# Two exponentials in a row on ScalarE, then their two copies, in an attention and expert kernel

## The chip, the cores and the metric

The kernel runs on one core of one Trainium2 chip. The metric is device time in microseconds (us), the median of several executions. Engines are named as the profile names them: PE is TensorE's matmul and PEld its weight load, DVE is VectorE, ACT is ScalarE, POOL is GpSimd, SP is SyncE, which issues the DMAs.

## The reference

One transformer block over x of 8 batches x 1024 tokens x 256. Cut to what matters:

```
mod = silu(c) @ wmod                       # shifts, scales and gates per batch
h = layernorm(x) * (1 + ca) + sa
q, k, v = h @ w_qkv                        # 16 heads of 64
attn = softmax(q @ k.T * 0.125)            # 1024 x 1024 per head and batch
x = x + ga * (concat(attn @ v) @ w_o)
h = layernorm(x) * (1 + cb) + sb
scores = softmax(h @ router_w + router_b)  # 8 experts, each takes its 512 best tokens
x = x + gb * scatter_add(gate * (relu(toks @ w1 + b1) @ w2 + b2))
```

## The kernel before

The attention phase fills the first 3560 us or so; the experts follow. Attention is one list of 128 groups, g = 16 * batch + t, one for each batch and head t. In a group the 1024 keys are 8 score tiles, j = 0 to 7, each 128 keys x 1024 queries. For each tile

- PE makes the scores in st_ps, of which there are two (tile j uses st_ps[j % 2]): `scores_first` (L1033) and `scores_last` (L1041). `scores_first` of tile j waits for the exponential of tile j - 2.
- ACT takes the exponential, `exp_tile` (L614), from st_ps into prob in fp32 (four buffers), and then copies prob to p_hi in fp16, `phi_tile` (L620; 13 buffers).
- POOL subtracts, `low` (L500): p_lo = prob - p_hi, also fp16. `low(n)` waits for `phi_tile(n)`, and `exp_tile(n)` waits for `low(n - 4)`, which frees its prob buffer.
- PE multiplies by the values one group later, `weighted(g - 1, p)` for p = 0 to 3, two blocks of 128 queries each: 8 matmuls with p_hi (L1066), then 8 with p_lo (L1075). The very first block waits for `phi_tile` 7 of the group before, and each of its 8 p_lo matmuls for the `low` of its tile.

Around this the four engines run, in an order written out by hand in each engine's program, all that the other groups need: the query and key projection of the group after next and of the next (`project`, L996, two halves of 512 tokens), its split by ACT into high parts (`high_q` L580, `high_k` L584) and by DVE into low parts (`lows`, L717 and L719), row maxima of the next group's scores (`max_tile` L1018 on PE, `reduce_max` L734 on DVE, and ACT's `crow` L588 of the negated maxima), values (L1004, L594, L727), the turned heads (`turn_heads` L980 on PE, `heads_turned` L599 on ACT; early in odd groups from 3 on, late in even ones), the output projection (`project_out` L987) and, in groups with t = 9 and 13 from batch 1 on, the turned rows of the next norm (`turn_h2` L965, `h2_turned` L603, two of each). All projections, values, turned tiles and output rows go through one PSUM bank, ms_ps; the next to fill it waits until ACT or DVE have emptied it. `max_tile(g + 1, 0)` waits for `lows(g + 1, 1)`.

POOL takes on more in some groups. After `low` of tile 5 it computes the reciprocal deviations of a layer norm (`mean_and_rstd`, nine small instructions, L480 to L488): in t = 4 for the next batch (`inv_std1`), in t = 6 and 10 for the batch before (`inv_std2`). In t = 5 and 6 it normalises four rows each (L520) between the first five `low`s, and in t = 7, 8, 11 and 12 it does rows of the second norm (L529, L534, L538). `scale_pair` (L508) follows the `low`s of tiles 1 to 4.

Each engine works its list in order, so an instruction that waits holds all behind it on that engine.

Of the kernel before, what the change touches and what calls it, by code (L numbers as in the profile page):

```python
# [60 lines left out]
def attention_phase(nc, k):  # L61
# [18 lines left out]
    def turned_early(g):  # L80
        return (g - 3) // 2 if g % 2 == 1 and g >= 3 else None

    def turned_late(g):
        return (g - 2) // 2 if g % 2 == 0 and g >= 2 else None
# [9 lines left out]
    def values_first(g):  # L94
        b, t = divmod(g, H)
        if 1 <= t <= 12:
            return 4 * b + (t - 1) // 4 + 1, (t - 1) % 4
        if t == 15 and b + 1 < B:
            return 4 * (b + 1), 0
        if t == 0 and b > 0:  # L100
            return 4 * b, 2
        return None

    def values_second(g):
        b, t = divmod(g, H)
        if t == 15 and b + 1 < B:
            return 4 * (b + 1), 1
        if t == 0 and b > 0:
            return 4 * b, 3
        return None  # L110
# [5 lines left out]
    def routed(g):  # L116
        b, t = divmod(g, H)
        return (b - 1, (t - 9) // 4) if b > 0 and t in (9, 13) else None
# [48 lines left out]
    with ExitStack() as ctx:  # L167
# [136 lines left out]
        def half_cols(h):  # L304
            return slice(h * HALF, (h + 1) * HALF)
# [5 lines left out]
        def tail_turn(half):  # L311
            return st_ps[1][:, half_cols(half)]
# [4 lines left out]
        def tail_h2(a, kt):  # L317
            return (max_ps if a == 0 else st_ps[0])[:, half_cols(kt)]
# [10 lines left out]
        def filled(*key):  # L329
            return fill_no[key] + 1  # L330
# [242 lines left out]
        @block.scalar  # L573
        def _(act):
            act.wait_ge(const_ld, 16 * N_CONST)
            nc.scalar.activation(sig_t[:], c_t[:], ACT.Exp, scale=-1.0).then_inc(c_exp, 1)

            def high_q(g, h):
                act.wait_ge(ms_full, filled("P", g, h))
                nc.scalar.activation(q_hh[g % 2][0:N, half_cols(h)], ms_ps[0:N, :], ACT.Copy).then_inc(high_ok, 1)  # L580

            def high_k(g, h):
                act.wait_ge(ms_full, filled("P", g, h))
                nc.scalar.activation(k_hl[g % 2][0:N, half_cols(h)], ms_ps[N:2 * N, :], ACT.Copy).then_inc(high_ok, 1)  # L584

            def crow(g):
                act.wait_ge(crow_mm, g + 1)
                nc.scalar.activation(q_lc[g % 2][N:N + 1, :], max_ps[0:1, :], ACT.Copy).then_inc(crow_ok, 1)  # L588

            def value_high(gi, f):  # L590
                act.wait_ge(ms_full, filled("V", gi, f))
                if gi >= 2:
                    act.wait_ge(pv_mm, 4 * HG * (gi - 1))
                nc.scalar.activation(v_all[gi % 2][:, 2 * f:2 * f + 2, :, 0:N],  # L594
                                     ms_ps[:].rearrange("p (k h n) -> p k h n", k=2, n=N), ACT.Copy).then_inc(vhi_ok, 1)

            def heads_turned(pg, half):
                act.wait_ge(ms_full, filled("T", pg, half))
                nc.scalar.activation(heads_t[:, pg % NP, half_cols(half)], ms_ps[:], ACT.Copy).then_inc(ms_free, 2)  # L599

            def h2_turned(b, a, kt):
                act.wait_ge(ms_full, filled("H", b, a, kt))
                nc.scalar.activation(h2_t[:, kt, :], ms_ps[:], ACT.Copy).then_inc(ms_free, 2)  # L603

            def exp_tile(n):
                act.wait_ge(st_mm, n + 1)
                j = n - (G - 1) * NQ
                if j >= RB and j % 2 == 1:
                    act.wait_ge(plo_odd, (j - RB + 1) // 2)
                elif j >= RB:  # L610
                    act.wait_ge(plo_ok, (G - 1) * NQ + (j - RB) // 2 + 1)
                elif n >= RB:
                    act.wait_ge(plo_ok, n - RB + 1)
                nc.scalar.activation(prob[:, n % RB, :], st_ps[n % 2][:], ACT.Exp, scale=SCALE).then_inc(exp_ok, 1)  # L614

            def phi_tile(n):
                if n >= RP:
                    act.wait_ge(pv_mm, 4 * ((n - RP) // NQ + 1))
                act.wait_ge(exp_ok, n + 1)
                nc.scalar.activation(p_hi[:, n % RP, :], prob[:, n % RB, :], ACT.Copy).then_inc(phi_ok, 1)  # L620

            for h in range(2):
                high_q(0, h)
                high_k(0, h)
            for f in range(4):
                value_high(0, f)
            high_q(1, 0)
            crow(0)
            high_k(1, 0)
            act.wait_ge(mods_st, 32)  # L630
            for g in range(G):
                n = g * NQ
                for j in (0, 1):
                    exp_tile(n + j)
                    phi_tile(n + j)
                if g + 1 < G:
                    high_q(g + 1, 1)
                    high_k(g + 1, 1)
                exp_tile(n + 2)
                phi_tile(n + 2)  # L640
                exp_tile(n + 3)
                if turned_early(g) is not None:
                    heads_turned(turned_early(g), 1)
                phi_tile(n + 3)
                exp_tile(n + 4)
                phi_tile(n + 4)
                if values_first(g):
                    value_high(*values_first(g))
                if routed(g):
                    h2_turned(*routed(g), 0)  # L650
                exp_tile(n + 5)
                phi_tile(n + 5)
                if values_second(g):
                    value_high(*values_second(g))
                if routed(g):
                    h2_turned(*routed(g), 1)
                exp_tile(n + 6)
                phi_tile(n + 6)
                if turned_late(g) is not None:
                    heads_turned(turned_late(g), 0)  # L660
                exp_tile(n + 7)
                phi_tile(n + 7)
                if g + 2 < G:
                    high_q(g + 2, 0)
                if g + 1 < G:
                    crow(g + 1)
                if g + 2 < G:
                    high_k(g + 2, 0)
            for half in range(2):
                act.wait_ge(tail_mm, half + 1)  # L670
                nc.scalar.activation(heads_t[:, NP - 1, half_cols(half)], tail_turn(half), ACT.Copy).then_inc(tail_turned, 1)
            for a in range(2):
                for kt in range(KT):
                    act.wait_ge(tail_mm, 2 + NQ + 3 * a + kt + 1)
                    if a:
                        act.wait_ge(tail_logits, 1)
                    nc.scalar.activation(h2_t[:, kt, :], tail_h2(a, kt), ACT.Copy).then_inc(tail_h2t, 1)
# [1044 lines left out]
```

## Time and profile before

| | us |
|---|---|
| median of 3 runs | 4010.33 (4006.7 to 4014.28) |
| profiled execution, its own time | 4011.71 |
| its span, first to last instruction | 4010.0 |
| PE busy | 3716.0 (93%) |
| POOL busy | 2825.6 (70%) |
| ACT busy | 2786.9 (70%) |
| DVE busy | 2375.4 (59%) |
| mean granted TensorE clock | 0.971 |

Busy time is summed over the whole span. Of idle time the profile says what ended it. The weight loads (PEld) run ahead of the matmuls, so a wait of PEld is in part hidden behind the matmul that is still running.

### The profile page before, as it was taken

The page shows a single profiled execution, that of the slowest core. Times are in us where ns is not written, and L with a number is a line of the kernel's source. Part 1 is how long each engine was busy: PE and PEld are TensorE (multiplying, and loading weights), DVE is VectorE, ACT ScalarE, POOL GpSimd, SP SyncE. Part 2 cuts the span into 40 slices and gives each one's busy share as a digit, 9 for nine tenths or more (in the row PEclk, how much of TensorE's full clock was granted, in tenths as well). Part 3 has the DMA queues.
Part 4 walks back from the last instruction along what each step waited for, and adds up shares of the span by engine and source line. Part 5 has one row for each costly group of instructions (what it writes and reads, how often), then busy time and mean ns, then how long its engine had stood idle before and what let it go on. Part 6 is the DMA issues. An engine that isn't in the chain of part 4 may idle for free. (4 is left out here: it accounts for less than half of the span.)

```text
span 4010.0 us, 74395 instructions
## 1 busy us (share of the span) xinstructions
PE 3716.0 (93%) x29213; PEld 2734.9 (68%) x29214; DVE 2375.4 (59%) x4645; ACT 2786.9 (70%) x3155; POOL 2825.6 (70%) x2101
## 2 busy tenths in 40 slices
PE   5999999999999999999999999999999999971687
PEld 3667777777777777777777777777777777761566
DVE  5655665565665565565665565556655555645564
ACT  2878777777777777777777677777777777740354
POOL 2787668786788678776888678766887668840454
PEclk8999999999999999999999999999999999985899
DMA  2111111111111111111111111111111111121243
GB/s 53 43 28 38 30 43 33 47 33 47 29 30 48 33 40 33 44 37 46 29 46 38 35 33 38 38 38 42 30 48 39 29 33 46 29 61 22 60 123 79
DMA packets 192366, 167.16 MB, mean 42 GB/s; under 512 B 106768, under 2 KB 162072, under 8 KB 192032
## 3 DMA queue, kind: packets, MB, share of 16 engines
q1 hardware_dynamic: 184352, 149.86, 15.0%
q0 software_dynamic: 7680, 12.72, 1.6%
q8 instruction: 225, 3.69, 0.4%
q14 instruction: 109, 0.89, 0.1%
HBM read 74.13 MB, written 21.29 MB: 24 GB/s over the span
## 5 line engine op out<-in xcount | busy, mean ns | idle before, releaser
L500 POOL TENSOR_TENSOR p_lo<-prob,p_hi 128x1024 f16<-128x1024 f32 x1020 | 2170.9, 2138 | 853.9 <-ACT p_hi L620 853.5
L734 DVE TENSOR_REDUCE row_max<-max_ps 128x1 f32<-128x512 f32 x2048 | 1312.7, 683 | 321.6 <-PE max_ps L1018 307.7
L614 ACT ACTIVATE prob<-st_ps 128x1024 f32<-128x1024 f32 x1024 | 1042.2, 1018 | 580.3 <-PE st_ps L1041 577.1
L620 ACT ACTIVATE p_hi<-prob 128x1024 f16<-128x1024 f32 x1024 | 1082.7, 1057 | 88.8 <-ACT prob L614 1.9
L1018 PE MATMUL max_ps<-k_hl,q_hh 128*128 128x512 f32 x2048 | 798.8, 455 | 36.6 <-DVE row_max L734 20.1
L1033 PE MATMUL st_ps<-q_hh,k_hl 128*128 128x512 f32 x2048 | 703.9, 435 | 0.0
L1041 PE MATMUL st_ps<-q_lc,k_h 128*128 128x512 f32 x2048 | 628.7, 398 | 17.7 <-ACT q_lc L588 0.5
L1066 PE MATMUL pv_ps<-v_all,p_hi 128*128 128x129 f16 x8144 | 633.4, 221 | 2.5 <-ACT p_hi L620 2.3
L717 DVE TENSOR_TENSOR q_lc<-ms_ps,q_hh 64x512 fp32r<-64x512 f32 x256 | 174.6, 682 | 737.2 <-ACT k_hl L584 737.2
L1066 PEld LDWEIGHTS pv_ps<-v_all,p_hi 128*128 128x128 f16 x8144 | 474.7, 98 | 122.9 <-issue 102.5
L1018 PEld LDWEIGHTS max_ps<-k_hl,q_hh 128*128 128x128 f32 x2048 | 357.4, 190 | 237.7 <-DVE row_max L734 130.0
L996 PE MATMUL ms_ps<-h_t,wqk 128*128 128x512 f32 x1024 | 494.7, 606 | 6.0 <-DVE k_hl L719 3.5
L1041 PEld LDWEIGHTS st_ps<-q_lc,k_h 128*128 128x128 f32 x2048 | 374.9, 188 | 147.8 <-issue 69.8
L1033 PEld LDWEIGHTS st_ps<-q_hh,k_hl 128*128 128x128 f32 x2048 | 361.2, 189 | 120.8 <-issue 58.9
L1075 PE MATMUL pv_ps<-v_all,p_lo 128*128 128x65 f16 x8144 | 415.3, 193 | 5.6 <-POOL p_lo L500 5.1
L1075 PEld LDWEIGHTS pv_ps<-v_all,p_lo 128*128 128x128 f16 x8144 | 342.7, 97 | 7.2 <-POOL p_lo L500 7.2
L747 DVE TENSOR_REDUCE pv_sum<-pv_ps 128x128 f32<-128x256 f32 x509 | 215.2, 423 | 181.2 <-PE pv_ps L1075 177.0
L996 PEld LDWEIGHTS ms_ps<-h_t,wqk 128*128 128x128 f32 x1024 | 184.6, 190 | 139.5 <-issue 123.4
L1004 PE MATMUL ms_ps<-wv_sb,h_t 128*128 128x256 f32 x1024 | 244.3, 382 | 0.0
L987 PE MATMUL ms_ps<-wo_sb,heads_t 128*128 128x256 f32 x944 | 234.4, 393 | 6.9 <-ACT h_t L603 2.7
L1004 PEld LDWEIGHTS ms_ps<-wv_sb,h_t 128*128 128x128 f32 x1024 | 196.0, 191 | 30.9
L508 POOL TENSOR_TENSOR heads<-pv_sum,pv_inv 128x128 f32<-128x128 f32 x512 | 206.7, 404 | 10.2 <-DVE pv_inv L748 10.2
(221 smaller groups left out, 3198.5 us busy)
## 6 DMA issues: line engine op xcount, KB each, us to landing
q_hh<-q_hh SPq DMA_DIRECT2D x256, 128.0 KB, 2.2
k_h<-k_hl SPq DMA_DIRECT2D x128, 256.0 KB, 2.9
wqk<-in_L_attn_w_qkv_dram SPq DMA_DIRECT2D x256, 64.0 KB, 2.2
w_sb<-in_L_ffn_w_dram SPq DMA_DIRECT2D x16, 1024.0 KB, 6.5
xin<-in_L_attn_inputs_dram SPq DMA_DIRECT2D x8, 1024.0 KB, 5.7
wo_sb<-in_L_attn_w_o_dram SPq DMA_DIRECT2D x16, 512.0 KB, 4.5
x_sb<-in_L_attn_inputs_dram SPq DMA_DIRECT2D x16, 512.0 KB, 4.4
out_dram<-x_sb SPq DMA_DIRECT2D x16, 512.0 KB, 4.7
```

The costliest lines, as they stand in the source:

```text
L500: nc.gpsimd.tensor_tensor(p_lo[:, n % RP, :], prob[:, n % RB, :], p_hi[:, n % RP, :], ALU.subtract).then_inc(plo_ok, 1)
L614: nc.scalar.activation(prob[:, n % RB, :], st_ps[n % 2][:], ACT.Exp, scale=SCALE).then_inc(exp_ok, 1)
L620: nc.scalar.activation(p_hi[:, n % RP, :], prob[:, n % RB, :], ACT.Copy).then_inc(phi_ok, 1)
L734: nc.vector.tensor_reduce(row_max[:, i, h:h + 1], max_ps[:, half_cols(h)], AX.X, ALU.max).then_inc(max_red, 1)
L987: mm = nc.tensor.matmul(ms_ps[:, 0:D], heads_t[:, a * (NP // 2) + i, tile_cols(q)], wo_sb[:, a, i, :], start=(i == 0), stop=(i == NP // 2 ...
L996: mm = nc.tensor.matmul(ms_ps[:], wqk[g % 2][:, kt].rearrange("p a n -> p (a n)"), h_t[:, kt, half_cols(h)], start=(kt == 0), stop=(kt == ...
L1004: mm = nc.tensor.matmul(ms_ps[:, i * HG * N:(i + 1) * HG * N], h_t[:, kt, tile_cols(2 * f + i)], wv_sb[:, kt, (gi % 4) * HG:(gi % 4 + 1) * ...
L1018: mm = nc.tensor.matmul(max_ps[:, half_cols(h)], q_hh[u][:, tile_cols(i)], k_hl[u][:, half_cols(h)], start=True, stop=True)
L1033: nc.tensor.matmul(st_ps[j % 2][:, half_cols(h)], k_hl[g % 2][:, tile_cols(j)], q_hh[g % 2][:, half_cols(h)], start=True, stop=False)
L1041: mm = nc.tensor.matmul(st_ps[j % 2][:, half_cols(h)], k_h1[g % 2][:, tile_cols(j)], q_lc[g % 2][:, half_cols(h)], start=False, stop=True)
L1066: nc.tensor.matmul(o, p_hi[:, (n + kb) % RP, tile_cols(q)], v_all[gi % 2][:, kb, g % HG, 0:VHI], start=(kb == 0), stop=False)
L1075: mm = nc.tensor.matmul(o[:, 0:VLO], p_lo[:, (n + kb) % RP, tile_cols(q)], v_all[gi % 2][:, kb, g % HG, 0:VLO], start=False, stop=(kb == N ...
```

## The change

Only the order of ScalarE's list changes. For tiles 0 and 1 the two exponentials come first and then the two copies; for tiles 2 and 3 likewise (an early `heads_turned` stays between the copies); for tiles 5 and 6 the copy of tile 5 moves behind the exponential of tile 6, past `value_high` or `h2_turned` where there is one. Tiles 4 and 7 stay as they are. No instruction is added or removed, and no wait is changed.

```diff
                 for j in (0, 1):
                     exp_tile(n + j)
+                for j in (0, 1):
                     phi_tile(n + j)
...
                 exp_tile(n + 2)
+                exp_tile(n + 3)
                 phi_tile(n + 2)
-                exp_tile(n + 3)
                 if turned_early(g) is not None:
                     heads_turned(turned_early(g), 1)
                 phi_tile(n + 3)
...
                 exp_tile(n + 5)
-                phi_tile(n + 5)
                 if values_second(g):
                     value_high(*values_second(g))
                 if routed(g):
                     h2_turned(*routed(g), 1)
                 exp_tile(n + 6)
+                phi_tile(n + 5)
                 phi_tile(n + 6)
```

ScalarE's list before, from tile 4 of group 2 (an even group: L594 is its values, L599 its late turned heads) through the first half of group 3, up to the early turned heads. x2 would mean two alike in a row:

```order
L614 ACTIVATE prob<-st_ps 128x1024
L620 ACTIVATE p_hi<-prob 128x1024
L594 ACTIVATE v_all<-ms_ps 128x8x64
L614 ACTIVATE prob<-st_ps 128x1024
L620 ACTIVATE p_hi<-prob 128x1024
L614 ACTIVATE prob<-st_ps 128x1024
L620 ACTIVATE p_hi<-prob 128x1024
L599 ACTIVATE heads_t<-ms_ps 128x512
```

The same place in the changed list; the copy of tile 5 has moved behind the exponential of tile 6, and the two copies are neighbours:

```order
L614 ACTIVATE prob<-st_ps 128x1024
L620 ACTIVATE p_hi<-prob 128x1024
L594 ACTIVATE v_all<-ms_ps 128x8x64
L614 ACTIVATE prob<-st_ps 128x1024 x2
L620 ACTIVATE p_hi<-prob 128x1024 x2
L599 ACTIVATE heads_t<-ms_ps 128x512
```

The start of group 3 before: tiles 0 and 1, the splits of the next group's projection (L580, L584), tiles 2 and 3 with the early turned heads (L599):

```order
L614 ACTIVATE prob<-st_ps 128x1024
L620 ACTIVATE p_hi<-prob 128x1024
L614 ACTIVATE prob<-st_ps 128x1024
L620 ACTIVATE p_hi<-prob 128x1024
L580 ACTIVATE q_hh<-ms_ps 64x512
L584 ACTIVATE k_hl<-ms_ps 64x512
L614 ACTIVATE prob<-st_ps 128x1024
L620 ACTIVATE p_hi<-prob 128x1024
L614 ACTIVATE prob<-st_ps 128x1024
L599 ACTIVATE heads_t<-ms_ps 128x512
L620 ACTIVATE p_hi<-prob 128x1024
```

And in the changed list, where the turned heads now follow one copy as well:

```order
L614 ACTIVATE prob<-st_ps 128x1024 x2
L620 ACTIVATE p_hi<-prob 128x1024 x2
L580 ACTIVATE q_hh<-ms_ps 64x512
L584 ACTIVATE k_hl<-ms_ps 64x512
L614 ACTIVATE prob<-st_ps 128x1024 x2
L620 ACTIVATE p_hi<-prob 128x1024
L599 ACTIVATE heads_t<-ms_ps 128x512
L620 ACTIVATE p_hi<-prob 128x1024
```

## Rows read from the trace of the kernel before

**Rows 1.** Mid-attention: busy us of PE, PEld, DVE, ACT, POOL; granted clock, DMA share, GB/s.

```profile
1100.00:2000.00 900.00, 882.32 (x7082) 649.01 (x7080) 540.49 (x1064) 678.91 (x762) 695.54 (x530) 0.99 0.15 38
```

**Rows 2.** Waits over the whole span: who waited for whom, total us, times, longest.

```profile
PEld max_ps L1018 <- DVE k_hl L719: 35.2, 114, 2.2
PEld pv_ps L1075 <- POOL p_lo L500: 7.2, 13, 1.2
PE ms_ps L987 <- ACT h_t L603: 2.7, 14, 0.2
POOL p_lo L500 <- ACT p_hi L620: 853.5, 518, 49.2
```

**Rows 3.** Timeline of ACT, start of group 52: start, duration, instruction, idle before.

```profile
1481.48 1.02 ACT L614 ACTIVATE prob<-st_ps 128x1024 f32<-128x1024 f32 x1 [0.26 <-PE st_ps L1041]
1482.60 1.06 ACT L620 ACTIVATE p_hi<-prob 128x1024 f16<-128x1024 f32 x1
...
1485.62 0.57 ACT L580 ACTIVATE q_hh<-ms_ps 64x512 fp32r<-64x512 f32 x1
1486.22 0.59 ACT L584 ACTIVATE k_hl<-ms_ps 64x512 fp32r<-64x512 f32 x1
```

**Rows 4.** Timelines of DVE and PEld, the same place a little later.

```profile
1487.56 0.69 DVE L719 TENSOR_TENSOR k_hl<-ms_ps,k_hl 64x512 fp32r<-64x512 f32 x1
1488.31 0.30 PEld L1018 LDWEIGHTS max_ps<-k_hl,q_hh 128*128 128x128 f32 x2 [0.28 <-DVE k_hl L719]
```

**Rows 5.** Timeline of PE: first quarters of group 55 and of group 57.

```profile
1564.43 1.96 PE L996 MATMUL ms_ps<-h_t,wqk 128*128 128x512 f32 x4
1570.03 0.60 PE L980 MATMUL ms_ps<-ident,heads 128*128 128x128 f32 x4
1617.96 1.96 PE L996 MATMUL ms_ps<-h_t,wqk 128*128 128x512 f32 x4
1623.68 0.60 PE L980 MATMUL ms_ps<-ident,heads 128*128 128x128 f32 x4
```

**Rows 6.** Timeline of ACT in group 57: exponential of tile 3, turned heads.

```profile
1623.73 1.00 ACT L614 ACTIVATE prob<-st_ps 128x1024 f32<-128x1024 f32 x1
1624.63 0.59 ACT L599 ACTIVATE heads_t<-ms_ps 128x512 f32<-128x512 f32 x1
```

**Rows 7.** Group 52 (t = 4): scores of tile 6, its exponential, late turned heads.

```profile
1498.25 0.62 PE L1041 MATMUL st_ps<-q_lc,k_h 128*128 128x512 f32 x2
1499.11 1.01 ACT L614 ACTIVATE prob<-st_ps 128x1024 f32<-128x1024 f32 x1
1502.46 0.60 ACT L599 ACTIVATE heads_t<-ms_ps 128x512 f32<-128x512 f32 x1 [1.20 <-PE ms_ps L980]
```

**Rows 8.** Group 52: low of tile 5, of 6 and 7; p_lo's weight load in group 53.

```profile
1499.28 2.14 POOL L500 TENSOR_TENSOR p_lo<-prob,p_hi 128x1024 f16<-128x1024 f32 x1 [2.58 <-ACT p_hi L620]
1505.01 4.25 POOL L500 TENSOR_TENSOR p_lo<-prob,p_hi 128x1024 f16<-128x1024 f32 x2
1509.31 0.10 PEld L1075 LDWEIGHTS pv_ps<-v_all,p_lo 128*128 128x128 f16 x1 [0.21 <-POOL p_lo L500]
```

**Rows 9.** Group 54 (t = 6): scores of tile 3, low of tile 2; weight load in group 55.

```profile
1541.66 0.62 PE L1041 MATMUL st_ps<-q_lc,k_h 128*128 128x512 f32 x2
1543.33 2.14 POOL L500 TENSOR_TENSOR p_lo<-prob,p_hi 128x1024 f16<-128x1024 f32 x1
1563.69 0.10 PEld L1075 LDWEIGHTS pv_ps<-v_all,p_lo 128*128 128x128 f16 x1 [0.78 <-POOL p_lo L500]
```

**Rows 10.** Group 58 (t = 10): low of tiles 6 and 7; weight loads in group 59.

```profile
1667.39 4.23 POOL L500 TENSOR_TENSOR p_lo<-prob,p_hi 128x1024 f16<-128x1024 f32 x2
1671.75 0.33 PEld L1075 LDWEIGHTS pv_ps<-v_all,p_lo 128*128 128x128 f16 x8
```

**Rows 11.** Group 57 (t = 9): weight loads of the output projection.

```profile
1635.53 1.59 PEld L987 LDWEIGHTS ms_ps<-wo_sb,heads_t 128*128 128x128 f32 x8 [0.47 <-issue]
```

**Rows 12.** Busy time and granted clock in five us of group 63 (columns as rows 1).

```profile
1800.00:1805.00 5.00, 5.00 (x21) 4.36 (x21) 1.48 (x3) 0.80 (x1) 2.13 (x1) 0.58 0.00 0
```

## The prediction

> **What bounds the kernel now.** I read busy time by stretch first. In attention PE is busy for 882 of 900 us, ACT for 679 and POOL for 696 [rows 1], so PE's own list sets the pace, and the reordering of ACT's list can only matter where PE waits for something that ACT feeds, directly or through DVE or POOL. The next view is therefore the list of waits, for what stands behind ACT. Three waits do [rows 2]. In 114 groups the weight load of the first maximum tile waits for DVE's k_hl, which waits for ACT's high_k, which stands behind the copies of tiles 0 and 1. In 13 groups the last p_lo load waits for POOL's subtraction, which follows ACT's copy. And 14 times the output projection waits for ACT's second h2_turned (t = 9 and 13 in seven batches), which stands behind the copy of tile 5. PE never waits for an exponential in a way that counts: a score tile is asked for two tiles after its buffer was read. The rest of the reading is the timeline of single groups, which repeat almost to the hundredth of a us. POOL idles 853.5 us before its subtractions, waiting for copies [rows 2]; in most groups it has room to be late, and I look for those where it has none.
>
> **Term A, the first maximum tile, a gain.** Before, exponential 0 ends at 1481.48 + 1.02 = 1482.50 and its copy starts at 1482.60, 0.10 later, because it waits for it [rows 3]. An instruction that waits for nothing new starts 0.10 before the one ahead of it ends: 1623.73 + 1.00 = 1624.73 against 1624.63 [rows 6]. From exponential 0 to high_q it takes 1485.62 - 1481.48 = 4.14 us [rows 3]. In the new order no copy waits for the instruction just ahead of it: 1.02 + 1.00 + 1.06 + 1.06 less four overlaps of 0.10 is 3.74, that is 0.40 less. PE's projection, which high_q also needs, ends just before that time, so it doesn't hold it. DVE's k_hl then ends 0.40 before 1488.25, and the weight load, which waits 0.28 for it [rows 4], waits no more. What PE gains by that is less than 0.28, since a matmul was still running. Group 55 shows it: there PE came late, and the wait is absent. From the projection to the turned heads it takes 1570.03 - 1564.43 = 5.60 us, against 1623.68 - 1617.96 = 5.72 in group 57 [rows 5]. So 0.12 us a group, times 114 groups, is 13.7 us. No row shows an exponential behind an exponential. From below, the pair high_q and high_k, 0.57 long but 0.60 apart [rows 3], bounds it: with 0.03 between instead of an overlap behind each exponential the four take 4.00, the load still waits some 0.14 and about half the gain is left, 7 us. I take 13.7, since the overlap row is an exponential's own.
>
> **Term B, the output projection, a gain.** In t = 9 and 13 h2_turned no longer stands behind a copy of 1.06 us. The matmul waits 0.19 us for it (2.7 over 14) [rows 2], the weight load is idle 0.47 [rows 11], a part of which is ordinary. The bounds are 0.19 and 0.47; the middle, 0.33, times 14 is 4.6 us.
>
> **Term C, copies that POOL needs, a loss.** Copy 5 now waits for the scores of tile 6. In group 52 these end at 1498.25 + 0.62 = 1498.87 [rows 7], exponential 6 can start 0.03 later, at 1498.90, and end at 1499.91; copy 5 starts 0.10 before that and ends at 1500.87, and POOL follows 0.08 later, at 1500.95 instead of 1499.28 [rows 8]. That is 1.67 late. What is queued behind on POOL is the nine small instructions of inv_std1 and the subtractions of tiles 6 and 7, all without a gap: 1505.01 + 4.25 = 1509.26, and PE's last p_lo load of group 53 follows at 1509.31 [rows 8]. So the chain has no slack, and the 1.67 goes to PE whole, with all of PE's list behind it (the projection, the scores, the next maxima). Three kinds of group have such a chain:
> - t = 4, seven batches: 7 x 1.67 = 11.7 us.
> - t = 6 in six batches, where norm rows keep POOL busy without a gap from the first subtraction on. Here it is copy 2 that counts. Scores 3 end at 1542.28 [rows 9], exponential 3 runs from 1542.31 to 1543.31, copy 2 to 1544.27, and POOL starts at 1544.35 instead of 1543.33, 1.02 late. As the group itself has become 0.12 shorter behind this place (term A), it is 1.14 for PE, on top of the 0.78 that it waits now [rows 9]: 6 x 1.14 = 6.8 us. Copy 5 would be ready in time here.
> - t = 10, seven batches: the chain is that of t = 4, but the last subtraction ends at 1667.39 + 4.23 = 1671.62, and the last of the eight loads starts at 1671.75 + 0.33 - 0.10 = 1671.98 [rows 10]. Slack 0.36, less the 0.05 from subtraction to load, leaves 1.67 - 0.31 = 1.36: 7 x 1.36 = 9.5 us. The last batch's t = 6 has no norm rows and is of this kind, about 1.3.
>
> Together 29.3 us. In the other groups nothing stands on POOL between subtractions 5 and 7, or the second norm's rows end early enough: there the last subtraction is held by copy 7, which doesn't move, and the later start of subtraction 5 disappears.
>
> **What costs nothing.** Late turned heads: copy 6 would now end at about 1501.8, and they wait for PE until 1502.46 [rows 7]; cover 0.6, and if it were gone PE's next projection would wait as long as it is late, in 63 groups. Early turned heads stand a good half us later, behind copy 2; the next user of their bank is PE's values, behind the scores of tile 4, later still. Buffers of prob: an exponential needs a subtraction four tiles back, always several us old. SP's list is untouched, and the query copies are issued earlier by what term A gives. The last group and the experts are left alone, within half a us.
>
> **The sum.** -13.7 - 4.6 + 29.3 = +11.0 us. The profiled execution took 4011.7, which gives 4022.7; the median of the runs shown is 1.4 lower, so the forecast is 4021 us, 0.27% slower. A difference of 0.2%, 8 us, is about what a measurement of this kernel can tell from no change. With the bounds of A (7 to 13.7) and B (2.7 to 6.6), and 1 us on C for a missing overlap's delay of copy 5, the sum lies between +9 and +21 if the steps hold.
>
> **The rivals.**
> - The gains alone. If PE met the last p_lo no later than now, say because a later copy is caught up by POOL within the group, A and B stay: 4010.3 - 18.3 = 3992 us. For it speaks POOL's idle time of 853.5 us; against it, that this idle time lies ahead of subtraction 5 and not behind it [rows 8]. It decides at t = 4: if low of tile 5 is late by under 0.6 us there, C falls below A and B. Chance 0.07.
> - No difference that can be told: the order is as written, but the delays are smaller, or PE's gains larger, by a few us, for instance because a stall makes waits elsewhere in its group disappear beyond those of A. Within 8 us, 4002 to 4018. Chance 0.15.
> - The losses alone. If the first maximum tile is next held by something else (the maxima's DVE list), A is lost: 4010.3 + 29.3 - 4.6 = 4035 us. Against it speaks group 55, in which nothing else held it [rows 5]. Chance 0.06.
> - The clock. The new stalls leave PE idle for 1.4 to 2 us in 20 or 21 groups. In group 63, behind a stretch with PE idle and only small matmuls, the granted clock of five us is 0.58, near the lower of its two levels, 1.2 GHz [rows 12]; that costs (1 - 0.58) x 5 = 2.1 us. If each new stall did this, 21 x 2.1 = 44 us would be added: 4065 us. Against it, the stall of 0.78 us in group 55 [rows 9] leaves no trace in the clock, and full work surrounds the stalls. Chance 0.04.
>
> The clock rival is also a rule of the Trainium skill, in the page TensorE: Matmul & The Clock Gate, Part 1: the full rate is earned by activity, and a sufficiently idle array goes back to half rate. By that rule longer stalls speak against this change; the trace agrees that the clock falls, but only where PE had almost nothing to do.
>
> **How the numbers follow.** The forecast's own case, 4014 to 4032 (the bounds of the sum, and 5 us below them for stalls that are in part made up for in their group), has 0.68. About seven tenths of it lie above the bound of 4018.4, so slower gets 0.48 + 0.06 + 0.04 = 0.58, same 0.20 + 0.15 = 0.35, faster 0.07. A range of 4006 to 4033 holds the likeliest case and most of the second.
>
> **What would show it.** In the changed profile the wait of L1018's load for k_hl should be gone from nearly all of the 114 groups, and that of p_lo's load for POOL should rise from 7.2 us in 13 places to about 36 in 20 or 21, with close to 2.0 us each at t = 5 and 7 and 1.4 at t = 11. The wait of L987 for L603 should be gone. The mean ACT idle time ahead of copies should drop. I am wrong if POOL catches up, if a wait for exponentials or turned heads appears in many groups, or if the clock falls in groups where it didn't.

## The result, and the profile after

The changed kernel takes 4023.88 us in the median (4020.27 to 4028.59, 7 runs), the kernel before 4010.33 (7 runs): ratio 1.0036, 95% interval 1.0026 to 1.0046. It is slower by 0.26 to 0.46%, where 4021 us and 0.27% were forecast. The profiled executions took 4011.71 and 4021.79 us, spans 4010.0 and 4020.1.

The busy times hardly tell anything (columns as rows 1; the same window of the changed kernel):

```profile
1100.00:2000.00 900.00, 875.06 (x7096) 648.38 (x7095) 536.47 (x1059) 664.74 (x761) 689.40 (x518) 1.00 0.15 38
```

PE is busy 875 of 900 us instead of 882 [rows 1], and all other engines are a little less busy too. What grew is waiting. The list of waits of the changed kernel (line numbers behind ScalarE's loop are one higher, so L1019 is L1018 and L1076 is L1075):

```profile
PEld pv_ps L1076 <- POOL p_lo L500: 36.1, 22, 2.0
PEld max_ps L1019 <- DVE k_hl L720: 1.8, 1, 1.8
```

Against [rows 2]: the wait for k_hl is gone from 113 of its 114 places, the wait for POOL has grown from 7.2 us in 13 places to 36.1 in 22, and that of the output projection for h2_turned is not in the list any more. From the two pages, the group of ACT's copies before and after, and that of PE's p_lo matmuls after (busy, mean ns, idle ahead, what ended most of it):

```profile
L620 ACT ACTIVATE p_hi<-prob 128x1024 f16<-128x1024 f32 x1024 | 1082.7, 1057 | 88.8 <-ACT prob L614 1.9
L620 ACT ACTIVATE p_hi<-prob 128x1024 f16<-128x1024 f32 x1024 | 1044.7, 1053 | 23.6 <-ACT prob L614 0.4
L1076 PE MATMUL pv_ps<-v_all,p_lo 128*128 128x65 f16 x8144 | 416.8, 193 | 33.5 <-POOL p_lo L500 33.5
```

The last row is PE's own idle time, 33.5 us behind POOL: it is not hidden by the weight load's running ahead.

**Where the time went.** The groups repeat so closely that their lengths, from one group's first exponential to the next one's, can be subtracted. PE multiplies by the values one group later, so a delay on POOL in a group with t = 4, 6 or 10 shows in the group with t = 5, 7 or 11. In the profiled executions:

| groups | number | forecast, us | measured, us |
|---|---|---|---|
| t = 5, batches 0 to 6 | 7 | +11.7 | +11.9 |
| t = 7, batches 1 to 6 | 6 | +6.8 | +10.2 |
| t = 11, and t = 7 of the last batch | 8 | +9.8 | +9.9 |
| t = 9 and 13, from batch 1 on | 14 | -6.3 | -7.6 |
| t = 15 | 7 | -0.8 | -4.3 |
| all others | 85 | -10.2 | -11.3 |

The forecasts are the terms of the prediction, A shared out at 0.12 a group. What lies before the first group and behind the last adds 1.3, and the sum is the 10.1 by which the spans differ. The t = 15 groups lose time to a lower clock in both kernels, but not all of them: five of the seven before and four after, with a mean granted clock of 0.90 to 0.95 over the group, are 31.8 to 33.8 us long, the others 30.6 or 30.7, and 28.3 to 28.4 in the first batch. Two groups that had a lower clock before and not after make -4.5 together, and one the other way round +1.1, so most of the -4.3 is of that kind.

**Term A, read again.** The start of group 52 in the changed kernel:

```profile
1487.58 1.94 ACT L614 ACTIVATE prob<-st_ps 128x1024 f32<-128x1024 f32 x2 [0.27 <-PE st_ps L1042]
1489.40 2.00 ACT L620 ACTIVATE p_hi<-prob 128x1024 f16<-128x1024 f32 x2
1491.29 0.58 ACT L580 ACTIVATE q_hh<-ms_ps 64x512 fp32r<-64x512 f32 x1
...
1493.23 0.69 DVE L720 TENSOR_TENSOR k_hl<-ms_ps,k_hl 64x512 fp32r<-64x512 f32 x1
1494.16 0.42 PEld L1019 LDWEIGHTS max_ps<-k_hl,q_hh 128*128 128x128 f32 x2
```

The four take 1491.29 - 1487.58 = 3.71 us to high_q; before, 4.14 [rows 3]; 3.74 was forecast. Two exponentials take 1.94, so one overlaps the other by some 0.1 like any other pair. DVE's k_hl ends at 1493.92, and the load at 1494.16 has no wait; before it came at once behind k_hl [rows 4]. In PE's list the quarter has the length of the group that had no wait before [rows 5], here group 57:

```profile
1626.46 1.96 PE L997 MATMUL ms_ps<-h_t,wqk 128*128 128x512 f32 x4
1632.06 0.60 PE L981 MATMUL ms_ps<-ident,heads 128*128 128x128 f32 x4
```

That is 5.60 us, as in group 55 before.

**Term B, read again.** Group 57, second h2_turned and the output projection:

```profile
1642.07 0.59 ACT L603 ACTIVATE h_t<-ms_ps 128x512 f32<-128x512 f32 x1
1642.87 0.89 PE L1019 MATMUL max_ps<-k_hl,q_hh 128*128 128x512 f32 x2
1643.60 1.89 PE L988 MATMUL ms_ps<-wo_sb,heads_t 128*128 128x256 f32 x8
```

L603 is over at 1642.66, long before PE comes to L988; ahead of PE there is only its own list. The groups are 0.54 shorter, of which 0.12 is term A.

**Term C, read again.** Group 52 and the weight loads at the start of group 53:

```profile
1504.87 1.02 ACT L614 ACTIVATE prob<-st_ps 128x1024 f32<-128x1024 f32 x1 [0.87 <-PE st_ps L1042]
1505.79 1.99 ACT L620 ACTIVATE p_hi<-prob 128x1024 f16<-128x1024 f32 x2
1506.91 2.14 POOL L500 TENSOR_TENSOR p_lo<-prob,p_hi 128x1024 f16<-128x1024 f32 x1 [2.87 <-ACT p_hi L620]
...
1508.42 0.60 ACT L599 ACTIVATE heads_t<-ms_ps 128x512 f32<-128x512 f32 x1 [0.63 <-PE ms_ps L981]
1512.66 4.22 POOL L500 TENSOR_TENSOR p_lo<-prob,p_hi 128x1024 f16<-128x1024 f32 x2
1516.94 0.10 PEld L1076 LDWEIGHTS pv_ps<-v_all,p_lo 128*128 128x128 f16 x1 [1.89 <-POOL p_lo L500]
```

ACT now idles 0.87 ahead of exponential 6, with the copy of tile 5 ready to run but listed behind it. POOL starts subtraction 5 at 1506.91, 19.33 behind the group's first exponential; before it was 1499.28 - 1481.48 = 17.80 [rows 3, 8]. That is 1.53 later, in a group that term A has made 0.12 shorter ahead of this place: a delay of 1.65, where 1.67 was forecast. The chain behind it is as long as before, and PE's last load waits 1.89 for it instead of 0.21 [rows 8]. The late turned heads had their cover: ACT still waits 0.63 for them.

### The profile page after: what moved, and what is told of

Its sections match the earlier page's. It is cut to its first block and busy times, and to the rows that moved or that the text cites. A ratio compares the mean times of both kernels' runs of the same rounds, so it can differ in the third digit from the quotient of the medians.

```text
span 4020.1 us, 74396 instructions
## 1 busy us (share of the span) xinstructions
PE 3704.9 (92%) x29214; PEld 2743.4 (68%) x29214; DVE 2375.9 (59%) x4645; ACT 2735.9 (68%) x3155; POOL 2822.3 (70%) x2101
## 5 line engine op out<-in xcount | busy, mean ns | idle before, releaser
L620 ACT ACTIVATE p_hi<-prob 128x1024 f16<-128x1024 f32 x1024 | 1044.7, 1053 | 23.6 <-ACT prob L614 0.4
L1019 PE MATMUL max_ps<-k_hl,q_hh 128*128 128x512 f32 x2048 | 786.5, 449 | 35.5 <-DVE row_max L735 19.6
L1019 PEld LDWEIGHTS max_ps<-k_hl,q_hh 128*128 128x128 f32 x2048 | 366.0, 190 | 214.7 <-DVE row_max L735 129.7
L1076 PE MATMUL pv_ps<-v_all,p_lo 128*128 128x65 f16 x8144 | 416.8, 193 | 33.5 <-POOL p_lo L500 33.5
L1076 PEld LDWEIGHTS pv_ps<-v_all,p_lo 128*128 128x128 f16 x8144 | 343.5, 97 | 36.2 <-POOL p_lo L500 36.1
L988 PE MATMUL ms_ps<-wo_sb,heads_t 128*128 128x256 f32 x944 | 231.6, 389 | 4.2 <-DVE h_t L712 2.2
L580 ACT ACTIVATE q_hh<-ms_ps 64x512 fp32r<-64x512 f32 x256 | 150.2, 587 | 120.9 <-PE ms_ps L997 117.8
```

The lines of the kernel that those rows point to most:

```text
L988: mm = nc.tensor.matmul(ms_ps[:, 0:D], heads_t[:, a * (NP // 2) + i, tile_cols(q)], wo_sb[:, a, i, :], start=(i == 0), stop=(i == NP // 2 ...
L1019: mm = nc.tensor.matmul(max_ps[:, half_cols(h)], q_hh[u][:, tile_cols(i)], k_hl[u][:, half_cols(h)], start=True, stop=True)
L1076: mm = nc.tensor.matmul(o[:, 0:VLO], p_lo[:, (n + kb) % RP, tile_cols(q)], v_all[gi % 2][:, kb, g % HG, 0:VLO], start=False, stop=(kb == N ...
```

## The experiments

All ratios are to the kernel before, on the same chip.

### Tiles 0 and 1 alone

```diff
                 for j in (0, 1):
                     exp_tile(n + j)
+                for j in (0, 1):
                     phi_tile(n + j)
```

> Tiles 0 and 1 alone in the new order (two exponentials, then two copies); tiles 2, 3, 5 and 6 as before. Theory (PE gains 0.12 to 0.13 us in each of the 114 groups where L1018's load waited for k_hl; POOL loses only where its chain has no gap): -14 us from the maxima, and in t = 6, where POOL is busy without a gap from the first subtraction, copy 0 is 0.7 us late and costs 0.8 us in each of six groups, +5 us, with +1 us for the t = 5 groups, whose wait for POOL does not shrink with the rest: about 4002 us, ratio 0.998. Rival (ScalarE's longer waits for scores slow the whole group, and the loss is spread over all groups): no faster than before, 4010 us or more.

Measured: 4004.5 us, ratio 0.9988 (0.9979 to 0.9997). Ordinary groups are 0.13 shorter, and the six t = 7 groups 0.85 longer each, 5.1 us together: copy 0 stands one exponential later, and where POOL's list has no gap from its first subtraction on, that arrives at PE. So this part gains less than term A. The row of the p_lo load's waits for POOL has the number of places of before, and longer waits:

```profile
PEld pv_ps L1076 <- POOL p_lo L500: 12.2, 13, 1.7
```

### Tiles 2 and 3 alone

```diff
-                phi_tile(n + 2)
                 exp_tile(n + 3)
+                phi_tile(n + 2)
```

> Tiles 2 and 3 alone in the new order. Theory: nothing but the six t = 6 groups can feel copy 2, 1.02 us each: +6 us, 4016 us, ratio 1.0015, and all of it in the periods of the t = 7 groups. Rival (spread loss): several us over all groups, ordinary groups longer by 0.05 us or more.

Measured: 4017.11 us, ratio 1.0018 (1.0009 to 1.0027). The t = 7 groups are 1.04 longer each, 6.2 us together, and the 85 ordinary groups together are 0.1 us longer. The loss is not spread.

### Tiles 5 and 6 alone

```diff
                 exp_tile(n + 5)
-                phi_tile(n + 5)
...
                 exp_tile(n + 6)
+                phi_tile(n + 5)
                 phi_tile(n + 6)
```

> Tiles 5 and 6 alone in the new order. Theory: copy 5 is 1.67 us late. +1.67 in seven t = 5 groups, +1.36 in eight groups that follow a t = 6 or 10 group without norm rows, +0.46 in six t = 7 groups, -0.43 in the 14 groups with t = 9 and 13: about +19 us, 4030 us, ratio 1.005, the worst of the three parts. Rival (the cost belongs to exponentials in a row as such): the three parts cost alike, some 4 to 5 us each.

Measured: 4028.78 us, ratio 1.0047 (1.0033 to 1.006). By groups: t = 5 +1.70 each, t = 11 +1.26, t = 7 +0.42, t = 9 and 13 -0.43, others 0.00 in the median. So this part carries the loss. The three parts alone sum to -0.12 + 0.18 + 0.47 = 0.53%, 21 us, against 0.36%, 14 us, of the whole. In the six t = 7 groups they overlap (0.85, 1.04 and 0.43 us alone, 1.15 together at full clock), since only the latest copy counts there: 6 x (2.32 - 1.15) = 7 us. In the profile of the whole change a lower clock takes 3.4 of that back (see below), so this explains the direction of the difference, and the medians are not measured closely enough to tell the rest. The waits:

```profile
PEld max_ps L1018 <- DVE k_hl L719: 33.8, 106, 2.1
PEld pv_ps L1075 <- POOL p_lo L500: 32.0, 22, 2.0
```

### The whole change with a later layer norm on POOL

```diff
-                    if j == 5 and t == 4 and b + 1 < B:
+                    if j == 7 and t == 4 and b + 1 < B:
                         inv_std1(b + 1)
-                    if j == 5 and t in (6, 10) and b > 0:
+                    if j == 7 and t in (6, 10) and b > 0:
                         inv_std2(b - 1, (t - 6) // 4)
```

> The whole change, and POOL's nine small instructions of the layer norm's deviations (t = 4, 6 and 10) moved from behind the subtraction of tile 5 to behind that of tile 7. Theory (the loss is POOL's chain between subtraction 5 and subtraction 7): the waits of p_lo's load for POOL vanish, those of before included, and only the gains are left: -15 us maxima, -6 us output projection, -7 us for the waits of before with what they hid: 3983 us, ratio 0.993. Rival (loss elsewhere): it stays near 4024 us.

Measured: 3979.19 us, ratio 0.9921 (0.9908 to 0.9935). In the t = 5 groups the length goes from 28.9 to 26.9, in t = 7 from 28.9 to 26.9, in t = 11 from 29.7 to 28.3: the stalls of these groups are gone, with copies 2 and 5 as late as in the changed kernel. POOL from subtraction 5 of group 52 on, and the p_lo loads of group 53:

```profile
1491.72 4.23 POOL L500 TENSOR_TENSOR p_lo<-prob,p_hi 128x1024 f16<-128x1024 f32 x2 [2.86 <-ACT p_hi L620]
1496.34 2.14 POOL L500 TENSOR_TENSOR p_lo<-prob,p_hi 128x1024 f16<-128x1024 f32 x1 [0.39 <-ACT p_hi L620]
1498.43 0.21 POOL L480 TENSOR_TENSOR mean<-stats 128x8 f32<-128x8 f32 x1
...
1499.54 0.34 PEld L1076 LDWEIGHTS pv_ps<-v_all,p_lo 128*128 128x128 f16 x8
1502.08 2.14 POOL L500 TENSOR_TENSOR p_lo<-prob,p_hi 128x1024 f16<-128x1024 f32 x1
```

Subtraction 5 starts 19.34 behind the group's first exponential (1472.38), as late as in the changed kernel, but 0.39 us of idle time now stands ahead of subtraction 7: the delay has been made up for, and the eight loads follow each other without a wait.

### Only what gains

Tiles 0 and 1 as in the change; the copy of tile 5 is moved only behind the second h2_turned, in the groups with t = 9 and 13.

```diff
                 exp_tile(n + 5)
-                phi_tile(n + 5)
+                if not routed(g):
+                    phi_tile(n + 5)
...
                     h2_turned(*routed(g), 1)
+                    phi_tile(n + 5)
                 exp_tile(n + 6)
```

> Only what gains: tiles 0 and 1 in the new order, and the copy of tile 5 moved behind the second h2_turned in the 14 groups with t = 9 and 13 alone (ahead of exponential 6). Theory: the result of tiles 0 and 1 alone, 4002 us, less 14 x 0.43 = 6 us: 3996 us, ratio 0.9965. Rival: if the output projection was held by something else at t = 9 and 13, no better than tiles 0 and 1 alone.

Measured: 3994.62 us, ratio 0.9962 (0.9949 to 0.9976). The 14 groups are 0.54 shorter, as in the whole change, 0.12 in tiles 0 and 1 alone.

### Only what gains, with the later layer norm

The edit of the last two together.

> As the one before (tiles 0 and 1, and the copy of tile 5 at t = 9 and 13), with POOL's layer norm deviations behind the subtraction of tile 7. Theory: once POOL's chain has slack the late copies of tiles 2 and 5 cost nothing, so this and the whole change with the late norm give the same, 3983 us, ratio 0.993. Rival: if late copies cost by themselves, this one is faster than the whole change with the late norm by 5 us or more.

Measured: 3979.75 us, ratio 0.9926 (0.9912 to 0.9939), against 0.9921 for the whole change with the later norm. The late copies of tiles 2 and 5 cost nothing by themselves.

### The kernel before with the later layer norm

> The kernel before, with POOL's layer norm deviations behind the subtraction of tile 7 and nothing else changed. Theory: only the 13 waits of before go, 7 x 0.13 + 6 x 0.72 = 5 us: 4005 us, ratio 0.9987. So the late norm explains 5 of the 41 us between the whole change and the whole change with the late norm; the rest is the loss that the change made. Rival (the late norm is itself the gain): 20 us or more here too.

Measured: 4002.93 us, ratio 0.9984 (0.9975 to 0.9993). The t = 7 groups lose 0.74 us in the median, the t = 5 groups 0.14 (1.13 in the first batch), 6.0 us together. So the later norm is worth 0.16% here, 6 us, and 1.15% in the changed kernel, from 1.0036 to 0.9921, some 46 us. By the groups' lengths the stalls of the changed kernel are 7 x 2.0 + 6 x 2.0 + 8 x 1.4 us and the clock's 3.4, together 41; the two medians are a few us apart from that.

### A double subtraction on POOL, in the changed kernel and in the one before

```diff
                 for j in range(NQ):
+                    if j == 5 and t == 4 and b + 1 < B:
+                        n = g * NQ + j
+                        pool.wait_ge(phi_ok, n + 1)
+                        step1(nc.gpsimd.tensor_tensor(p_lo[:, n % RP, :], prob[:, n % RB, :], p_hi[:, n % RP, :], ALU.subtract))
```

> The whole change, and at t = 4 in seven batches POOL does the subtraction of tile 5 twice (same values, about 2.2 us more ahead of the rest of its chain). Theory: every us of POOL's chain there is a us of PE: 7 x 2.2 = 15 us more than the whole change, about 4038 to 4040 us at full clock, with waits of some 4.2 us at t = 5. The clock: in the profile of the whole change the granted clock fell behind a wait of 2.0 us in two of six t = 7 groups, 1.7 us each, and in none of the seven t = 5 groups. If the length of the stall decides, it falls in most of the t = 5 groups here, another 1.7 to 3 us each, 4050 to 4060 us; if not, no fall at t = 5.

> The kernel before with the same doubled subtraction at t = 4 and nothing else. Theory: the chain had no slack before either, so 7 x 2.2 = 15 us, 4025 us, ratio 1.004, with waits of 2.5 us at t = 5. Rival (the chain has room that the change used up): under 8 us. Clock: waits of 2.5 us, if it falls in some of the seven, 1.7 us each on top.

Measured: 4051.37 us, ratio 1.0106 (1.0087 to 1.0124), in the changed kernel; 4035.02 us, ratio 1.0063 (1.0045 to 1.0081), in the one before. In the kernel before, 4025 us were expected, and a lower clock on top in some groups. Where the clock stays up, the t = 5 groups of the kernel before grow from 27.2 to 29.4 us, that is by the 2.2 of the added work: the chain had no room before either. But that is so in two of the seven. The other five take 30.7 to 31.1, and in the changed kernel all seven take 32.5 to 32.7, where 28.9 + 2.2 = 31.1 would be the price at full clock. The mean granted clock is 1.00 over the two and 0.94 to 0.95 over the five; over the seven of the changed kernel it is 0.90 to 0.95. So the difference goes with the clock: in the kernel before the seven groups are 24.0 us longer together, of which 7 x 2.2 = 15.4 is the work and the rest, some 8.5 us in five groups, the clock. Two windows of the kernel before with the doubled subtraction, in group 53, where the clock stays, and in group 69, where it falls behind the wait (columns as rows 1):

```profile
1532.00:1534.00 2.00, 2.00 (x13) 1.17 (x13) 0.00 (x0) 1.09 (x2) 2.00 (x2) 1.00 0.00 0
...
1972.00:1974.00 2.00, 2.00 (x13) 0.96 (x10) 0.50 (x2) 0.18 (x1) 2.00 (x2) 0.54 0.00 0
```

And the changed kernel with it, in group 53, behind two waits of PE's last two loads for POOL:

```profile
1531.00:1533.00 2.00, 2.00 (x3) 0.86 (x3) 0.43 (x2) 0.00 (x0) 2.00 (x2) 0.50 0.00 0
```

```profile
1527.56 0.10 PEld L1080 LDWEIGHTS pv_ps<-v_all,p_lo 128*128 128x128 f16 x1 [2.04 <-POOL p_lo L500]
1529.64 0.10 PEld L1080 LDWEIGHTS pv_ps<-v_all,p_lo 128*128 128x128 f16 x1 [1.99 <-POOL p_lo L500]
```

0.50 is the lower of the clock's two levels, 1.2 GHz.

## Why the prediction was right, and where it was off

- **What bounds the kernel.** PE's list does; the loss sits in the groups named and is zero elsewhere, which tiles 2 and 3 alone show best: 6 us in six groups, nothing in 85.
- **Term A**, 0.12 us a group: 0.13 measured, with exponentials overlapping as the row of another pair said. The lower bound for a missing overlap was not needed.
- **Term B** was sized too small: 0.33 a group forecast, 0.43 measured (tiles 5 and 6 alone). It was taken as the middle between the matmul's wait and the load's; the load's idle time, 0.47 [rows 11], was nearly all real.
- **Term C**: +1.67, +1.14 and +1.36 forecast for the three kinds of group; measured +1.70, +1.15 (the four t = 7 groups at full clock) and 1.24 + 0.12 = 1.36. The later norm removes all of it, the doubled subtraction adds to it one for one (in the kernel before, 2.2 us in the two groups at full clock; in the changed one the waits of t = 5 grow from 1.9 to 4.0), and the late copies without the chain cost nothing. This cause is shown.
- **The cover of the late turned heads, of the buffers and of SP** held: no new wait of theirs costs a group anything. The wait list has a new row of 8.5 us in 14 places, turned heads' load behind POOL's heads; but the same load stood idle as long before, 59 times and 35.7 us, all put down to "issue" (waiting for nothing that the profile shows), of which 45 times and 27.2 us are left. The t = 8 and t = 12 groups in which the row stands are 0.11 to 0.18 shorter, like the ordinary ones.
- **The clock** was the step that was not right. The prediction gave it 0.04 as something that all stalls do or none, and put it at nothing in the sum; a clock that falls in groups where it didn't before was one of its signs of being wrong. It happens to some: in two of the six t = 7 groups, which are 2.82 and 2.85 longer instead of 1.15. Group 23 of the changed kernel, the load behind its wait and the clock behind that:

```profile
691.54 0.10 PEld L1076 LDWEIGHTS pv_ps<-v_all,p_lo 128*128 128x128 f16 x1 [1.95 <-POOL p_lo L500]
```

```profile
692.00:694.00 2.00, 2.00 (x15) 1.20 (x13) 0.50 (x2) 0.43 (x1) 2.00 (x2) 0.70 0.00 0
694.00:696.00 2.00, 2.00 (x4) 0.92 (x3) 0.00 (x0) 0.44 (x1) 2.00 (x2) 0.50 0.00 0
```

  These two make 3.4 of the 13.0 us that the groups other than t = 15 sum to. It goes the way of the remaining difference, 4021 forecast against 4023.9, but that difference lies within the interval and can't be divided further. In the other direction, the ordinary groups and those with t = 9 and 13 gave 2.4 us more than forecast (-11.3 and -7.6 against -10.2 and -6.3). The two misses partly cancel, so that the total came so near is in part luck.

  The answer to the rival was that work on both sides would hide stalls of 2 us, and mostly, not always, it does. The Trainium skill, page TensorE: Matmul & The Clock Gate, Part 1, has the array's rate fall back when it is idle enough; the traces agree in these two groups at t = 7 and, with longer waits, at t = 5.
- **The gains alone, and no difference**, two rivals, both needed POOL to make up the delay within the group. It does so once the norm is out of the way (3979 us), which is the very condition that the first one named.
- **The losses alone** needed something else to hold the first maximum tile. Nothing did: ordinary groups are 0.13 shorter.

## What to carry to other kernels

An engine that is busy for only 70% of the span can still have no room at one place: count what stands in its list between the delayed instruction and the one that the bounding engine waits for, group by group, and not its idle time over the span. Putting a copy behind another exponential that itself waits for its scores is cheap for the engine that runs both (the dependency gaps went from 88.8 to 23.6 us) and is paid for elsewhere. Before giving up such a reordering, look for work in the chain that nobody waits for: moving nine small instructions turned 0.36% slower into 0.79% faster. The gaining moves alone come to 0.38%, and with the nine instructions moved to the same as the whole (0.74%).

## What the runs showed of the hardware that was not expected

- The granted clock answers stalls one by one and not always. Behind waits of PE's last p_lo loads of 1.2 to 1.3 us (8 groups of the changed kernel), 1.6 to 1.7 us (12 groups with t = 7, in tiles 0 and 1 alone and in only what gains) and 1.8 us (6 groups with t = 7, in tiles 2 and 3 alone) it never fell. Behind 1.9 to 2.0 us it fell at t = 7, in 2 of 6 groups of the changed kernel and in 3 of 6 of that with the doubled subtraction, and at t = 5 in none of 12, six in the changed kernel and six in tiles 5 and 6 alone. Behind 2.4 us, over two loads, in the kernel before with the doubled subtraction it fell in 4 of 6, and behind 3.4 us there in its only one; behind 4.0 us and more in 7 of 7. Group 5 waits 2.8 us over two loads in the changed kernel and in tiles 5 and 6 alone, and keeps the clock in both. A fall costs 1.4 to 1.9 us in these groups. So a stall costs its length, and in these runs those of 1.9 us and more sometimes cost a fall besides; the length alone doesn't decide. What does was not tried.
- Two exponentials in a row overlap by about 0.1 us (1.94 for two), and a copy that waits for the instruction just ahead starts 0.1 behind it, so each such dependency costs 0.2 us against two that don't depend on each other.
